# Attention and feed-forward layer: the program written out, and the last pair of heads finished inside feed-forward groups 1 to 4

## The diff under test

All 32 pairs and all groups are written out one after the other, with constants in the waits. The feed-forward buffers no longer lie in the memory of the probabilities; x1 (the input of the feed-forward part) has three buffers instead of two. Both first layer norms of groups 0 and 1 are made inside pair 31. Pair 30 is projected after the turn of group 0. Pair 31 is split in group 1, spread and inverted in group 2, scaled in group 3 and projected in group 4, by the same functions that the other pairs use, with the results in banks 4 and 5. The inverse goes through memory (DMA) as for the other pairs.

```diff
-        sil = stage[:, 0:HB * GROUP]
-        h_buf = [stage[:, (1 + s) * HB * GROUP:(2 + s) * HB * GROUP] for s in range(2)]
-
-        x1_buf = [a[0][:, :].bitcast(F32) for a in (q_hi, q_lo)]
-        x1_t = [a[0][:, :].bitcast(F32) for a in (k_hi, k_lo)]
+        sil_a = v_slot[0][:, :, :].rearrange("p t n -> p (t n)")
+        sil_b = x_slot[:, :, :].rearrange("p l n -> p (l n)").bitcast(F32)
+        sil = [sil_a[:, 0:GROUP], sil_a[:, GROUP:2 * GROUP], sil_b[:, 0:GROUP]]
+        h_all = w_split[:, :, :, :].rearrange("p j k n -> p (j k n)").bitcast(F32)
+        h_buf = [h_all[:, s * HB * GROUP:(s + 1) * HB * GROUP] for s in range(2)]
+
+        x1_buf = [a[0][:, :].bitcast(F32) for a in (q_hi, q_lo, k_lo)]
+        x1_t = [a[0][:, :].bitcast(F32) for a in (k_hi, m_tile)]
...
+        late = ps[:, 4 * 512:6 * 512]
...
-            for k in range(3):
-                pair(Pair(eng, k // 2, k % 2), k, False)
-            with eng.Fori(1, (PAIRS - 2) // 2) as i:
-                kept = {}
-                for off in (1, 2):
-                    this = Pair(eng, i, off)
-                    this.kept = kept
-                    pair(this, 2, False)
-            last_pair(Pair(eng, LAST // 2, LAST % 2))
+            for number in range(LAST):
+                pair(Pair(eng, 0, number), min(number, 2), False)
+            last_pair(Pair(eng, 0, LAST))
 
         def over_groups(eng, step):
 
-
-
-
-            def alone(number):
-                step(Pair(eng, 0, number), lambda k: 0 <= number + k < GROUPS)
-
-            alone(0)
-            alone(1)
-            with eng.Fori(1, GROUPS // 2 - 1) as i:
-                kept = {}
-                for off in range(2):
-                    g = Pair(eng, i, off)
-                    g.kept = kept
-                    step(g, lambda k: True)
-            for number in range(GROUPS - 2, GROUPS + 1):
-                alone(number)
+            for number in range(GROUPS + 1):
+                def has(k, number=number):
+                    return 0 <= number + k < GROUPS
+                step(Pair(eng, 0, number), has)
...
+            fetch_sums(LAST)
+            spread_inverse(LAST)
...
+                if last:
+                    rstd_of(g0, 0, True)
                 for c in range(2):
                     tot = prob_sum[p.parity][:, c, heads, :]
                     for kt in range(1, KT):
@@ -484,15 +466,16 @@
                             pool.wait_ge(summed, p.times(2 * ADDS, done - 1))
                             a = tot
                         pool.tensor_tensor(tot, a, probs[:, kt, heads, :], ALU.add).then_inc(summed, 1)
+                        if last and done == 1:
+                            rstd_of(g1, 0, True)
                         if last and done == 7:
-                            rstd_of(g0, 0, True)
+                            add_x(g0)
                         if last and done == 8:
-                            add_x(g0)
-                        if last and done == 11:
+                            add_x(g1)
+                        if last and done == 10:
                             rstd_of(g0, 1, False)
-                            rstd_of(g1, 0, True)
                 if last:
-                    add_x(g1)
+                    rstd_of(g1, 1, False)
 
             def rstd_of(g, k, shifted):
...
+                    if step == 8 and last:
+                        first_norm(Pair(act, 0, 0))
+                        first_norm(Pair(act, 0, 1))
                     if step == 8:
                         keep_o(p, 0, behind < 2)
                     if step == SPREAD_AT and behind:
                         keep_sum(q, ring_of("SPREAD"), behind == 1)
-                    if step == 11 and last:
-                        first_norm(Pair(act, 0, 0))
                 if not last:
                     keep_max_rows(n)
+                if last:
+                    turn_kept(Pair(act, 0, 0))
                 keep_o(p, 1, False)
...
+                if g.number == 1:
+                    split_sum(end, 0, True)
+                    split_sum(end, 1, True)
+                if g.number == 2:
+                    keep_sum(end, late, False)
...
-            turn_kept(Pair(act, 0, 0))
-            first_norm(Pair(act, 0, 1))
-            split_sum(end, 0, True)
-            split_sum(end, 1, True)
-            keep_sum(end, side, False)
...
-                if last:
-                    project_o(q, side)
-
-            over_pairs(pe, pair, lambda p: pair(p, 2, True))
             end = Pair(pe, LAST // 2, LAST % 2)
-
-            def project_end(half):
-
-                for t in range(KT // 2):
-                    part = half * (KT // 2) + t
-                    pe.wait_ge(end_normed, part + 1)
-                    mm = pe.matmul(down_ps[:, t * D:(t + 1) * D], o_norm[:, part * 128:(part + 1) * 128],
-                                   wp_slot[end.parity][:, :], start=True, stop=True)
-                mm.then_inc(end_projected, 1)
...
-                if g.number == 0:
-
-                    pe.wait_ge(y_added, LAST)
-                    spread_sum(end, side)
-                    pe.wait_ge(o_kept, 2 * PAIRS)
-                if g.number == 1:
-                    pe.wait_ge(end_added, 1)
-                    project_end(1)
-                    pe.wait_ge(end_added, 2)
+                if g.number == 2:
+                    pe.wait_ge(h_ready, g.times(HB))
+                    spread_sum(end, late)
+                if g.number == 4:
+                    pe.wait_ge(h_ready, g.times(HB))
+                    project_o(end, late)
                 if has(-1):
                     down(g.step(-1))
                 if has(0):
@@ -976,14 +946,18 @@
                 if has(1):
                     turn(g.step(1))
                 if g.number == 0:
+                    pe.wait_ge(o_kept, 2 * PAIRS)
+                    pe.wait_ge(y_added, LAST)
+                if g.number == 2:
                     pe.wait_ge(sum_kept, PAIRS)
+                if g.number == 4:
+                    pe.wait_ge(y_added, PAIRS)
                 if has(0):
                     gate_up(g, 2)
-                if g.number == 0:
-                    pe.wait_ge(wp_here[end.parity], end.second(16, 16))
-                    project_end(0)
-
+
+            over_pairs(pe, pair, lambda p: pair(p, 2, True))
             turn(Pair(pe, 0, 0))
+            project_o(end.step(-1), side)
...
+                dve.wait_ge(y_added, PAIRS - PB)
+                first_norm(g0)
+                first_norm(g1)
                 for c in range(2):
                     tot = prob_sum[p.parity][:, c, 1:2, :]
                     for kt in range(1, KT):
@@ -1110,39 +1087,15 @@
                         if done == 6:
                             split_sum(q, 0)
                             split_sum(q, 1)
-                        if done == 6:
-                            dve.wait_ge(y_added, PAIRS - PB)
-                            first_norm(g0)
-                        if done == 9:
+                        if done == 7:
+                            second_stats(g0)
+                        if done == 10:
                             invert(q)
-                        if done == 10:
-                            second_stats(g0)
-                        if done == 11:
-                            first_norm(g1)
+                            second_stats(g1)
                         if done == 12:
                             second_apply(g0)
-                norm_o(q)
-                add_y(q, side)
-
-            def norm_end(*parts_now):
-
-                for part in parts_now:
-                    dve.wait_ge(sum_kept, PAIRS)
-                    dve.wait_ge(o_normed, LAST)
-                    cols = slice(part * (S // KT), (part + 1) * (S // KT))
-                    dve.reciprocal(row_inv[:, cols], row_sum[:, cols]).then_inc(end_inverted, 1)
-                for part in parts_now:
-                    dve.wait_ge(end_inverted, part + 1)
-                    dve.wait_ge(o_kept, 2 * PAIRS)
-                    dve.wait_ge(projected, LAST)
-                    cols = slice(part * (S // KT), (part + 1) * (S // KT))
-                    dve.tensor_tensor(o_norm[:, cols], o_raw[LAST % 2][:, cols], row_inv[:, cols], ALU.mult)\
-                       .then_inc(end_normed, 1)
-
-            def add_end(half):
-                dve.wait_ge(end_projected, half + 1)
-                y = y_tok[:, (2 * B - 2 + half) * (S // 2):(2 * B - 1 + half) * (S // 2)]
-                dve.tensor_tensor(y, down_ps, y, ALU.add).then_inc(end_added, 1)
...
-                if not g.early:
-                    dve.wait_ge(x1_turned, g.times(1, -1))
-                    dve.wait_ge(r2_ready, g.times(1, -1))
+                if g.number >= 3:
+                    dve.wait_ge(x1_turned, g.times(1, -2))
+                    dve.wait_ge(r2_ready, g.times(1, -2))
...
+            end = Pair(dve, LAST // 2, LAST % 2)
+
             def group(g, has):
```

(87 more changed lines are left out.)

## The computation

```python
# x: (4, 1024, 128) f32, 16 heads of 64, HIDDEN = 384, integer feed-forward weights times 1/127
q, k, v = split_heads(x @ w_q), split_heads(x @ w_k), split_heads(x @ w_v)
attn = softmax(einsum('bnqd,bnkd->bnqk', q, k) * 64 ** -0.5)
o = einsum('bnqk,bnkd->bnqd', attn, v)                    # heads joined: (4, 1024, 1024)
y = o @ w_proj + b_proj + x
y = (y - mean(y)) * rsqrt(var(y) + 1e-6) * ln_gamma + ln_beta
x = layernorm(x + y)                                      # eps 1e-5, no gain
h = silu(x @ wg.T) * (x @ wu.T)
x = layernorm(x + h @ wd.T)
```

## Baseline

| what | before |
|---|---|
| time, median of 3 runs | 1427.33 us |
| time of the profiled execution, its span | 1425.68 us, 1423.9 us |
| instructions | 26705 |
| PE, DVE, ACT, POOL busy | 1347.4, 1088.2, 813.4, 1197.6 us |
| chain that ended last: PE, DVE, issue | 66%, 16%, 10% of the span |
| instruction packets (two queues) | 16 of together 0.26 MB, 14 of together 0.11 MB |

### Its profile

The page is one execution under the profiler, slowest core; times in us unless marked ns, Lnnn a source line. Parts: engine busy times, 40 slices in busy tenths (PEclk is TensorE's granted clock), DMA queues, the critical chain, the costliest instruction groups (busy, mean ns, idle before and its releaser), DMA issues.

```text
span 1423.9 us, 26705 instructions
## 1 busy us (share of the span) xinstructions
PE 1347.4 (95%) x9481; PEld 575.9 (40%) x9481; DVE 1088.2 (76%) x1063; ACT 813.4 (57%) x911; POOL 1197.6 (84%) x566
## 2 busy tenths in 40 slices
PE   4899999999999999999999999999999999997796
PEld 2334444334444444434444444433444444432454
DVE  5677777788878777778877877778887877777774
ACT  3366555666556655566655655565665565555354
POOL 5389989988888888988888888998888888898463
PEclk9899999999999999999999999999999999999799
DMA  4000000010000000010000000100000000000001
GB/s 145 7 9 24 24 24 24 23 35 17 8 22 23 23 23 23 23 37 15 9 21 22 23 23 23 37 23 23 15 8 22 23 23 23 17 17 18 0 23 38
DMA packets 43214, 34.13 MB, mean 24 GB/s; under 512 B 20784, under 2 KB 38320, under 8 KB 43184
## 3 DMA queue, kind: packets, MB, share of 16 engines
q1 hardware_dynamic: 41376, 31.39, 8.0%
q10 hardware_dynamic: 1808, 2.36, 0.5%
HBM read 22.81 MB, written 2.35 MB: 18 GB/s over the span
## 4 chain that ended last, share of the span: by engine, by line
PE 66%; DVE 16%; issue 10%; ACT 5%; POOL 2%; DMA 1%; DVEq 0%; ACTq 0%; POOLq 0%; SPq 0%
PE ps L810 23%; PE ps L830 17%; PE ps L815 7%; DVE sum_split L1044 7%; PE ps L790 7%; PE ps L743 5%; DVE y_tok L1058 3%; PE ps L841 2%; PE ps L849 2%; ACT sum_split L614 2%; DVE k_lo L1017 1%; ACT k_hi L569 1%; DVE tile_max L1022 1%; DVE q_lo L1011 1%; PE ps L955 1%
## 5 line engine op out<-in xcount | busy, mean ns | idle before, releaser
L486 POOL TENSOR_TENSOR prob_sum<-prob_sum,probs 128x1024 f32<-128x1024 f32 (+1 forms) x384 | 973.0, 2534 | 33.3 <-POOL prob_sum L486 0.5
L1022 DVE TENSOR_REDUCE tile_max<-ps 128x2 f32<-128x1024 f32 x512 | 591.0, 1215 | 64.8 <-PE ps L790 61.2
L598 ACT ACTIVATE probs<-ps 128x1024 f32<-128x1024 f32 x512 | 522.7, 1023 | 62.4 <-PE ps L815 29.8
L830 PE MATMUL ps<-probs,v_slot 128*64 128x512 f32 x2048 | 455.2, 595 | 0.0
L830 PEld LDWEIGHTS ps<-probs,v_slot 128*64 128x64 f32 x2048 | 153.9, 137 | 263.0 <-issue 224.7
L486 POOL TENSOR_TENSOR prob_sum<-probs 128x1024 f32<-128x1024 f32 (+1 forms) x64 | 149.5, 2335 | 116.6 <-ACT probs L598 116.5
L1044 DVE TENSOR_TENSOR sum_split<-prob_sum,sum_split 128x1024 f16<-128x1024 f32 x64 | 196.4, 3107 | 18.4 <-ACT sum_split L614 18.2
L790 PE MATMUL ps<-k_hi,q_hi 64*128 64x512 f16 x1024 | 197.5, 383 | 11.6 <-DVE tile_max L1022 11.4
L810 PE MATMUL ps<-q_hi,k_hi 64*128 64x512 f16 x1024 | 196.6, 381 | 5.6 <-ACT probs L598 2.3
L810 PE MATMUL ps<-q_hi,k_lo 64*128 64x512 f16 x1024 | 194.2, 376 | 0.0
L810 PE MATMUL ps<-q_lo,k_hi 64*128 64x512 f16 x1024 | 194.2, 376 | 0.0
(11 more groups left out here) (92 smaller groups left out, 952.2 us busy)
## 6 DMA issues: line engine op xcount, KB each, us to landing
row_inv<-inv_dram SPq DMA_DIRECT2D x62, 256.0 KB, 3.8
w_slot<-w_split SPq DMA_DIRECT2D x31, 192.0 KB, 2.2
x_tok<-in_L_attn_x_dram SPq DMA_DIRECT2D x4, 512.0 KB, 13.6
x_slot<-x_split SPq DMA_DIRECT2D x4, 512.0 KB, 2.9
wp_slot<-in_L_attn_w_proj_dram SPq DMA_DIRECT2D x32, 64.0 KB, 2.1
out_dram<-x_split SPq DMA_DIRECT2D x8, 256.0 KB, 2.3
m_tile<-max_rows SPq DMA_DIRECT2D x64, 2.0 KB
sum_t<-row_sum SPq DMA_DIRECT2D x62, 4.0 KB, 2.0
```

What stands on the lines that cost most here:

```text
L486: pool.tensor_tensor(tot, a, probs[:, kt, heads, :], ALU.add).then_inc(summed, 1)
L598: act.activation(probs[:, step % KT, :, :], ring_of(f"S{step}").rearrange("p (h n) -> p h n", h=2), ACT.Exp).then_inc(exped, 1)
L830: mm = pe.matmul(o_ps[ROWS[h], :], v_slot[p.parity][:, kt, ROWS[h]], probs[:, kt, h, :], start=kt == 0, stop=kt == KT - 1)
L1022: dve.tensor_reduce(tile_max[:, m // 2::KT, m % 2], couple_of(m).rearrange("p (h n) -> p h n", h=2), AX_X, ALU.max).then_inc(row_max, 1)
```

## Expected

The prediction took TensorE to set the pace in attention, busy 1180.65 of 1200 us. Its terms, 2 + 11.5 - 7 + 3, were summed to 9 us off, giving 1418 us, range 1407 to 1431.

## On the chip

Faster: a run takes 2.7% less time than it did.

The kernel after takes 1387.93 us (median of 4 runs, 1387.28 to 1389.37) against 1425.97 us before (4 runs), a ratio of 0.9731 with a 95% interval of 0.9714 to 0.9747. The profiled spans differ by 1423.9 - 1386.0 = 37.9 us.

What follows compares the result with a forecast made beforehand.

Steps and rivals of the forecast that it cites:

- the first term of the sum: In the attention pairs: writing the loops out removes only branches and register arithmetic on TensorE, counted as 2 us.
- its terms for the end of the kernel: Feed-forward groups after the pairs: 11.5 us out of group 0, 7 us bought back later, some 3 us of waits won.
- 11.5 us out of group 0: Group 0: first down projection starts about 9 us earlier without split, reciprocals and half projections, and runs 2.6 us shorter.
- 7 given back: Groups 1 to 4: 13 us of moved work, partly absorbed by VectorE, nearly none by TensorE; 7 us on the path.
- 3 won in the groups behind: Six later groups: third x1 buffer and earlier normalisation attack TensorE's waits of 1.70 and 0.63 us before turns; some 3 us.
- the earlier turn and the longer pair 31 cancel: Behind the last exponentials: hiding group 0's turn gains about 1.5 us; the second first-norm in pair 31 takes about 1.6.
- The rival: All 31 pairs: instruction fetch costs half a microsecond each, adding 15 us, ending at 1434 us; chance of slower 0.17.

## Afterwards

### Why the prediction was wrong

The direction was right, the size was not: 1418 us was forecast within 1407 to 1431, and 1387.9 was measured. The step that failed is the first term of the sum, 2 us for writing the loops out, argued from TensorE being busy 98% of the attention. With the pairs alone written out the kernel fell by 29 us, and in the traces the looped pairs give back 35.4 us. So that the forecast pointed the right way was owed to its terms for the end of the kernel, which bring 5 of the 38 us. (Its terms add up to 9.5, not 9.)

**Main cause.** From one pair's addition to y on VectorE to the next one's, a looped pair took 39.75 us, a written-out one 38.49 us. With the pairs alone written out, and nothing else of the change, the kernel took 1395.9 us against 1424.7; with all of the change but the pairs in a loop it took 1419.1. The 1.26 us a pair have two causes, which overlap, and most of both comes from ScalarE's loop: ScalarE gets to its exponentials late, and by that the split of the sums meets an addition on GpSimd.

*The split meets another engine's work.* VectorE subtracts a f16 copy from the sums (two operands in SBUF) while GpSimd adds probabilities. These two instructions never ran together: in the loops the subtraction came 0.31 or 0.40 us behind the start of an addition and took 3.1 us instead of 1.23, and TensorE waited for it. With a 0.74 us memset put on GpSimd so that its addition came behind the subtraction, the looped kernel fell from 1424.7 to 1408.4 us, and a pair from 39.75 to 39.10. With a 0.52 us copy put on ScalarE in the written-out kernel, so that the subtraction came 0.29 us behind the addition, that kernel went up from 1387.9 to 1420.1 us, and a pair from 38.49 to 39.64. So this cause hangs on about 0.4 us of position: 0.31 behind before, 0.11 ahead after. Two memsets put on VectorE itself ahead of the subtraction, in the written-out kernel, did not bring the cost (1389.3 and 1389.5 us): the subtraction began 0.16 and 0.70 us behind the addition's recorded start, and still it was the addition that waited. Why is open.

*ScalarE's own waits.* With the collision removed the looped pair still took 39.10 us, 0.61 more than a written-out one. In the loop a register instruction stands between the wait for the scores and most exponentials, and they begin 0.10 us behind their scores instead of 0.02; that shows as starts 1.16 and 1.08 us apart in turn, not 1.08, and makes 0.54 of the 0.61 us. Writing out TensorE's pairs alone changed nothing (1426.1 against 1426.3 us). Writing out ScalarE's alone gave 1401.0, with exponentials 1.08 us apart, 18 of 28 pair intervals at 38.49 us and 10 at 39.50, those in which the subtraction lost against an addition asking in the same hundredth of a microsecond. The branch at the loop's end is not the cause: it comes once in two pairs and takes 0.045 us on ScalarE. The Trainium skill, "Advanced Engine Details and Errata", section "Control Flow Timing", gives some 0.11 us for a compare-and-branch; here it was recorded with 0.045 us on ScalarE and 0.22 on TensorE, and these count.

*The two do not add up.* The collision alone costs 1.15 us a pair, ScalarE's waits alone 0.61, and both together 1.26. In the looped kernel TensorE waits for the split 0.46 us a pair in the mean, in the written-out kernel with the late copy 0.96; the difference fits the 0.54 us by which the slower exponentials hold TensorE back anyway.

**What the busy share hid.** TensorE's busy time is drawn from overlapping matmuls, so a queue fed 0.08 us late at every second step still looks full. 98.4% before and 99.3% after differ by less than a point, while the matmuls started in the same 1200 us rose by 3%. The comparison that would have shown it was in the trace of before: the interval between the first two y additions, in a pair written out already, was 38.49 us, and the next 27 were 39.7 to 39.8.

**The end of the kernel** was forecast nearly well: 11.5 us out of group 0 (measured 10.8: the first down projection starts 8.1 us earlier and takes 2.84 us, not 5.49), then 7 given back less 3 won in the groups behind, 4 net (measured 5.8). The end gives 4.9 us, forecast 7.5. That the earlier turn and the longer pair 31 cancel held too: the first gate projection starts 44.9 us behind the addition at the head of pair 31 before and 45.0 after. The waits of TensorE before its turns in the later groups became shorter, 0.94 and 0.45 us instead of 1.70 and 0.63, and did not go.

**The rival**, that fetching a program written out in full costs half a microsecond a pair, did not come true: instruction packets rose from 30 to 108, and the first 28 pair intervals of the kernel after were all 38.48 or 38.49 us.

### What to carry to other kernels

Before costing the removal of a loop, compare a looped iteration with a peeled one in the trace, by the starts of one instruction; the busy share of an engine with overlapping instructions cannot tell. Look for register instructions between a wait and the short instructions that feed the busiest engine. When VectorE and GpSimd both run two-input operations on SBUF, look at which one asks first where a third engine waits: here a few tenths of a microsecond upstream decided who paid, and a cheap filler on an engine with slack was worth 1% one way and 2% the other. Effects found one at a time need not add up: here 1.15 and 0.61 us made 1.26.

### What was unexpected of the hardware

Adding 0.74 us of work to GpSimd in each pair made the looped kernel 16 us faster; adding 0.52 us to ScalarE made the written-out one 32 us slower. With a memset running on VectorE ahead of the subtraction, the addition that had a recorded start 0.70 us before the subtraction waited for it all the same (4.06 us); so the recorded start is not always the moment that decides, and what does there is open. With nothing running on VectorE, 0.29 us behind was enough to lose. GpSimd's additions waiting on constants followed one another 2.50 us apart, those waiting on registers 2.43: single steps in a loop can be shorter while the whole is longer.
